# A vision block on eight cores: rest keys summed on VectorE, token means by products, the root on ScalarE

**Profiler page.** The page is one execution under the profiler, slowest core; times in us unless marked ns, Lnnn a source line. Parts: engine busy times, 40 slices in busy tenths (PEclk is TensorE's granted clock), DMA queues, the critical chain, the costliest instruction groups (busy, mean ns, idle before and its releaser), DMA issues.

```text
span 93.8 us, 2621 instructions; the slowest of 8 cores (88.6 to 93.8 us)
## 1 busy us (share of the span) xinstructions
PE 79.2 (84%) x904; PEld 61.2 (65%) x904; DVE 55.0 (59%) x134; ACT 38.0 (41%) x73; POOL 39.8 (42%) x61
## 2 busy tenths in 40 slices
PE   2996941999997946999959999989968799999980
PEld 2973721689785934766638888748955577777740
DVE  4019998231029798689979991651699447123130
ACT  2300000051028859968495945022372945222300
POOL 6939970001772599989959873000032100000000
PEclk9999997555599999999999999999999999999999
DMA  0969999997000000049491389708932000000003
GB/s 6 276 173 285 289 284 356 357 337 288 22 3 0 7 3 7 3 113 92 99 138 12 98 203 259 314 28 202 202 56 9 0 0 0 0 0 0 0 0 126
DMA packets 6417, 10.91 MB, mean 116 GB/s; under 512 B 1701, under 2 KB 4870, under 8 KB 5894
## 3 DMA queue, kind: packets, MB, share of 16 engines
q1 hardware_dynamic: 6406, 10.76, 44.2%
HBM read 8.36 MB, written 2.40 MB: 115 GB/s over the span
## 4 chain that ended last, share of the span: by engine, by line
PE 66%; DVE 15%; issue 5%; DMA 5%; ACT 5%; SPq 1%; DVEq 0%; ACTq 0%
PE bank L488 14%; PE bank L631 9%; PE bank L640 8%; DVE pos L1017 7%; DMA small<-in_small 5%; PE bank L402 4%; PE bank L606 4%; PE bank L448 3%; PE bank L596 3%; PE bank L564 3%; PE bank L381 3%; PE bank L526 2%; PE bank L514 2%; PE bank L413 2%; PE bank L422 2%
## 5 line engine op out<-in xcount | busy, mean ns | idle before, releaser
L488 PE MATMUL bank<-front,alpha_diag 128*128 128x288 f32 (+1 forms) x60 | 13.1, 366 | 1.1 <-DVE sums L1003 1.1
L488 PEld LDWEIGHTS bank<-front,alpha_diag 128*128 128x128 f32 x60 | 10.4, 190 | 5.1 <-issue 2.9
L911 POOL TENSOR_TENSOR rstd<-var,half_pow 96x3 f32<-96x3 f32 x3 | 2.6, 851 | 23.8 <-DVE var L1064 14.0
L951 POOL TENSOR_SCALAR front<-u 128x648 f32<-128x648 f32 x10 | 9.7, 969 | 3.2 <-ACT u L794 1.7
L1112 DVE SCALAR_TENSOR_TENSOR front<-front,u 128x648 f32<-128x648 f32 x10 | 8.8, 901 | 1.2 <-POOL front L951 1.2
L1017 DVE TENSOR_SCALAR pos<-small 128x36 f32<-128x36 f32 x2 | 6.8, 3447 | 4.3 <-DMA small<-in_small 4.3
L631 PE MATMUL bank<-xnT,w_up 128*128 128x288 f32 x32 | 8.8, 408 | 0.0
L799 ACT ACTIVATE front<-front 128x648 f32<-128x648 f32 x10 | 7.4, 744 | 3.3 <-DVE front L1112 3.1
L640 PE MATMUL bank<-gT,w_down 128*128 128x288 f32 x32 | 8.7, 406 | 0.0
L1081 DVE TENSOR_TENSOR acc<-bank,rb 128x288 f32<-128x288 f32 x8 | 3.7, 458 | 8.3 <-PE bank L631 8.2
L848 ACT ACTIVATE gT<-acc,hid_bias 128x288 f32<-128x288 f32 x8 | 4.3, 535 | 9.3 <-DVE acc L1081 9.3
(11 more groups left out here) (127 smaller groups left out, 142.7 us busy)
## 6 DMA issues: line engine op xcount, KB each, us to landing
front<-in_front SPq DMA_DIRECT2D x6, 272.0 KB, 5.9
w_exp<-in_w_exp SPq DMA_DIRECT2D x1, 1028.0 KB, 12.4
up_scratch<-half_up SPq DMA_DIRECT2D x2, 514.0 KB, 7.6
w_exp<-up_scratch SPq DMA_DIRECT2D x4, 257.0 KB, 4.8
w_con<-in_w_con SPq DMA_DIRECT2D x1, 1024.0 KB, 14.9
down_scratch<-half_down SPq DMA_DIRECT2D x4, 256.0 KB, 6.0
w_con<-down_scratch SPq DMA_DIRECT2D x4, 256.0 KB, 4.8
w_attn<-in_wqk SPq DMA_DIRECT2D x1, 512.0 KB, 8.5
```

The costliest lines, as they stand in the source:

```text
L488: ins = pe.matmul(held[PART_BANK[x]][:, PART_AT[x]:PART_AT[x] + width], alpha_diag[:, hg, x * NF + f, :], n[:, c % NBUF, x * MAIN:x * MAIN ...
L951: pool.tensor_scalar(n[:, c % NBUF, :], u[:, c % UBUF, :], 1.0, ROUND, ALU.mult, ALU.add).then_inc(rounded, 1)
```

**Starting point.**

| | us |
|---|---|
| median of 3 runs (lowest, highest) | 96.35 (95.49, 101.95) |
| the profiled execution, time | 95.41 |
| its span, core 0, the slowest | 93.8 |
| shortest span of a core (core 3), clock 1.000 | 88.6 |
| TensorE / VectorE / ScalarE / GpSimd busy, core 0 | 79.2 / 55.0 / 38.0 / 39.8 |
| mean granted TensorE clock, core 0 | 0.945 |

**Computes.**

```python
h = patchify(images, 16) @ W_proj.T + b_proj + pos_emb        # 64 images x 36 tokens, width 256
x = layernorm(h)
q, k, v = x @ Wq.T + bq, x @ Wk.T + bk, x @ Wv.T + bv         # 16 heads of 16
sim = (q @ k.T) / sqrt(16) / (abs(temperature) + 0.1)
scores = sum(alpha[head, f] * sin(2 * pi * sim / freq[f] + phi[head, f]) for f in range(5))
w = sigmoid(scores); w = w / (w.sum(-1) + 1e-10)
o = (w @ v) @ Wo.T + bo
h = h + layernorm(o) * gamma + beta
x = layernorm(h) @ W_exp + b_exp                              # 256 -> 1024
x = gelu(butterfly(x, up_weights) + up_bias)                  # 10 stages of 2x2 mixing
out = h + butterfly(x, down_weights) @ W_con + b_con + down_bias
```

**Modification.** VectorE multiplies the rest keys' sines by alpha and adds them in SBUF, and TensorE sums the two wide parts only; the second head group sums in banks of its own. The token means come from products with a constant matrix, the centring from a subtraction, the deviation from a root on ScalarE and a reciprocal on VectorE. The diagonal matrices and ten growth products move from GpSimd to ScalarE and VectorE; the output bias moves from TensorE to ScalarE. The second normalisation takes its mean from row sums and subtracts it after the transposes. The orders of loads, stores and engine lists change with it, and the four fractions of the value products are put between other work.

```diff
@@ banks of the second half's sums, and the accumulation on TensorE
-        held = banks[BANKS - 2:]
+        held = banks[BANKS - 2:], banks[4:6]
...
-                if c == NF:
-                    pe.wait_ge(sums_kept, 2)
-                for x in (0, 1, 2):
-                    width = min(MAIN, COLS - x * MAIN)
-                    ins = pe.matmul(held[PART_BANK[x]][:, PART_AT[x]:PART_AT[x] + width],
-                                    alpha_diag[:, hg, x * NF + f, :], n[:, c % NBUF, x * MAIN:x * MAIN + width],
-                                    start=(f == 0 and x < 2), stop=(f == NF - 1), skip_group_check=True)
+                if c == NF:
+                    wait_drained(pe, "fold", 1, 0)
+                    wait_drained(pe, "fold", 0, 1, 1)
+                for x in range(2):
+                    ins = pe.matmul(held[hg][x][:, 0:MAIN], alpha_diag[:, hg, x * NF + f, :],
+                                    n[:, c % NBUF, x * MAIN:(x + 1) * MAIN],
+                                    start=(f == 0), stop=(f == NF - 1), skip_group_check=True)
@@ VectorE: the rest keys' sums in SBUF
+            def sum_rest(c):
+                hg, f = divmod(c, NF)
+                dve.wait_ge(sin_ready, c + 1)
+                at = (hg * UPARTS + 2) * NF + f
+                alpha = col["alpha"][:, at:at + 1]
+                if f == 0:
+                    ins = dve.tensor_scalar(rest_sum[:, hg, :], n[:, c % NBUF, 2 * MAIN:], alpha, None, ALU.mult)
+                else:
+                    dve.wait_ge(rest_summed, c)
+                    ins = dve.scalar_tensor_tensor(out=rest_sum[:, hg, :], in0=n[:, c % NBUF, 2 * MAIN:], scalar=alpha,
+                                                   in1=rest_sum[:, hg, :], op0=ALU.mult, op1=ALU.add)
+                ins.then_inc(rest_summed, 1)
@@ first normalisation: TensorE, ScalarE, VectorE
-                for k in range(EC):
-                    wait_drained(pe, "tok", k)
-                    for ek in range(EC):
-                        ins = pe.matmul(tiles[ek][:, 0:TOKENS], cen[:, int(ek != k), :], h0[:, k, :],
+                for k in range(EC):
+                    wait_drained(pe, "tok", k)
+                    ins = pe.matmul(b[:, 0:TOKENS], averages[:, :], h0[:, k, :], start=(k == 0), stop=(k == EC - 1))
...
-                    for tt in range(NT):
-                        ins = pe.matmul(b[0:TT, tt:tt + 1], sq[:, k, tt * TT:(tt + 1) * TT], mean_col[:, :],
+                    ins = pe.matmul(b[:, 0:TOKENS], averages[:, :], sq[:, k, :], start=(k == 0), stop=(k == EC - 1))
...
+                drain(act.activation(std[:, :], b[:, 0:TOKENS], ACT.Sqrt, bias=eps[:, 0:1]), "var")
...
+                ins = dve.tensor_tensor(hc[:, ek, :], h0[:, ek, :], b[:, 0:TOKENS], ALU.subtract)
...
+                wait_drained(dve, "var")
+                dve.reciprocal(rb[:, :], std[:, :]).then_inc(rb_ready, 1)
@@ GpSimd: two alpha products, the first inverse deviation and ten growth products leave it
-            for hg in range(HG):
-                diagonal_alphas(hg)
-            inv_stds(0)
-            for h in ("up_low", "down_high"):
-                for r in range(HALF):
-                    grow(h, r)
@@ ScalarE: the second half's diagonal matrices; VectorE: the first half's
+                for x in range(UPARTS * NF):
+                    at = UPARTS * NF + x
+                    ins = act.activation(alpha_diag[:, 1, x, :], ident, ACT.Identity, scale=col["alpha"][:, at:at + 1])
...
+                dve.tensor_tensor(alpha_diag[:, 0], ident.unsqueeze(1).to_broadcast([P, UPARTS * NF, P]),
+                                  alphas.to_broadcast([P, UPARTS * NF, P]), ALU.mult).then_inc(alpha_ready[0], 1)
@@ order of VectorE (front, end of the chain)
+            averaging()
             dve.wait_ge(loaded["small"], 16)
             positions()
-            centring()
             constants()
+            diagonal_alphas()
+            ones_columns()
             for ek in range(EC):
                 keep_tokens(ek)
-            ones_columns()
             for ek in range(EC):
                 keep_centred(ek)
-            token_variances()
+            for h in ("up_low", "down_high"):
+                for r in range(HALF):
+                    grow(h, r)
+            inverse_deviations()
...
-            drain_v((0, 1, 2, 3))
+            sum_rest(6)
+            sum_rest(7)
+            drain_v((0, 1))
+            sum_rest(8)
+            drain_v((2, 3))
+            sum_rest(9)
@@ order of the loads and stores
+            load("up_low", factors["up_low"][:, :], t["up_low"])
             load("wqk", w_attn[:, 0:2], t["wqk"])
+            load("down_high", factors["down_high"][:, :], t["down_high"])
             load("wvo", w_attn[:, 2:4], t["wvo"])
-            load("up_low", factors["up_low"][:, :], t["up_low"])
-            load("down_high", factors["down_high"][:, :], t["down_high"])
...
-            sp.wait_ge(up_stored, 16 * 2)
-            for g in range(DIAG):
-                sp.dma_start(w_exp[g * SPAN:(g + 1) * SPAN, :, :].rearrange("p b e -> p (b e)"), up_rows[g])\
-                  .then_inc(loaded["up_back"], 16)
             for g in range(DIAG):
                 wait_drained(sp, "fold", 1, g)
             for g in range(DIAG):
                 sp.dma_start(down_rows[g], half_down[g * SPAN:(g + 1) * SPAN, :, :].rearrange("p b e -> p (b e)"))\
                   .then_inc(down_stored, 16)
+            sp.wait_ge(up_stored, 16 * 2)
+            for g in range(DIAG):
+                sp.dma_start(w_exp[g * SPAN:(g + 1) * SPAN, :, :].rearrange("p b e -> p (b e)"), up_rows[g])\
+                  .then_inc(loaded["up_back"], 16)
@@ TensorE: the output bias leaves it (ScalarE spreads it), and the end of the kernel
-            def out_bias_row():
-                for tt in range(NT):
-                    pe.matmul(o_tile(tt), ones_row[:, :], row_bo[:, :], start=(tt != 1), stop=False,
+                act.activation(banks[turn["o", i][0]][0:TT, 0:tiles * E].rearrange("p (a e) -> p a e", a=tiles),
+                               row_bo[:, :].unsqueeze(1).to_broadcast([TT, tiles, E]), ACT.Identity)\
...
-            fold_down("down_low", [("down", g) for g in range(DIAG)])
-            pe.wait_ge(h1_ready, NT)
-            for ek in range(EC):
-                turn_residual(ek)
-            for tt in range(NT):
-                ln_turn(tt)
-            spread_rstd("rb2", 2)
+            spread_mean()
+            turn_residual()
...
-            for m in range(3):
+            for m in range(2):
+                hidden(m)
+            pe.wait_ge(loaded["down_back"], 16 * DIAG)
+            pe.wait_ge(grow_step["down_low"], HALF)
+            pe.wait_ge(oc_ready, NT)
+            fold_down("down_low", [("down", g) for g in range(DIAG)])
+            spread_rstd("rb2", 2)
+            for m in (2, 3):
                 hidden(m)
@@ VectorE: mean of the second normalisation from row sums, and its subtraction
+                dve.scalar_tensor_tensor(out=mean2[:, :], in0=scaled_sum[:, :], scalar=1.0 / E, in1=hb_mean[:, :],
+                                         op0=ALU.mult, op1=ALU.add).then_inc(mean2_ready, 1)
...
+                dve.tensor_tensor(xnT1[:, ek, :], b[:, 0:TOKENS], mean_rows[:, :], ALU.subtract).then_inc(x1_ready, 1)
```

More of the change, by code:

```diff
@@ L92, in turn_order @@
 def turn_order():
-    front = [("tok", ek) for ek in range(EC)] + [("hc", ek) for ek in range(EC)]
-    front += [("k", 0), ("var",), ("q", 0), ("rb",), ("k", 1), ("q", 1)]
+    front = [("tok", ek) for ek in range(EC)]
+    front += [("mu",), ("var",), ("k", 0), ("q", 0), ("k", 1), ("q", 1)]
     names = [(name, i % 6) for i, name in enumerate(front)]
[L97 to L106, removed]
+    names += [(("s", 0, 0), 4), (("s", 0, 1), 5), (("v",), 3), (("vr",), 0), (("s", 1, 0), 1), (("s", 1, 1), 2)]
+    names += [(("fold", 0, r, g), (4, 5, 1, 2)[g]) for r in range(2) for g in range(DIAG)]
+    names += [(("fold", 1, g), (4, 0, 1, 2)[g]) for g in range(DIAG)]
+    names += [(("o", 0), 6), (("o", 1), 7), (("hbT", 0), 1)]
+    names += [(("val", hg, vp), (0, 2, 3, 1)[2 * hg + vp]) for hg in range(HG) for vp in range(2)]
+    names += [(("oT", 0), 4), (("hbT", 1), 0), (("oT", 1), 5), (("ub",), 2), (("up", 0, 0), 3), (("bT",), 1)]
+    names += [(("up", 0, 1), 0), (("up", 1, 0), 4), (("up", 1, 1), 5), (("mean",), 1), (("hT", 0), 3), (("hT", 1), 0)]
+    names += [(("m1", 0), 2), (("m1", 1), 4)] + [(("down", g), (6, 7, 5, 1)[g]) for g in range(DIAG)] + [(("rb2",), 3)]
+    names += [(("m1", m), (0, 5, 1, 2, 4, 3)[m - 2]) for m in range(2, NB)]
     order = {}
     for name, bank in names:
-        order[name] = (bank, sum(b == bank for b, _ in order.values()))
+        order[name] = (bank, sum(b == bank and other[0] != "o" for other, (b, _) in order.items()))
     return order
@@ L151, in build @@
         h1 = sb("h1", TT, NT, E)
-        xn = sb("xn", TT, NT, E)
+        oc_sum = sb("oc_sum", TT, NT)
```

(156 more changed lines are left out.)

225 lines of the change are left out of this document (108 added, 117 removed).

**Effect.** The edit saved 3.6% of the run time.

The changed kernel takes 91.80 us (median of 4 runs, 91.42 to 96.74) against 95.92 us before (94.76 to 101.95), 4.1 us less by the medians. The ratio is 0.9637, with a 95% interval of 0.9533 to 0.9741: faster by 3.6%, 3.5 us. Each kernel here has executions in which cores are given a lower clock and the time is longer (101.95 and 96.74 us are such); the medians count them and the ratios do not. The forecast was 84.5 us, with 81.5 to 88.5 as its range.

A forecast was written before the change was run, and what follows sets the result against it. One engine after another binds: VectorE at the front, TensorE in the chain of sines, after the change VectorE and GpSimd there. 7.5 + 3 + 1.5 - 0.5 = 11.5 us off 95.5 to 96.35 gives 84.5 us, range 81.5 to 88.5.

The forecast's parts named there:

- The reading in the forecast: Front: VectorE's two 36-column position additions, 6.81 us, are held up by GpSimd's two alpha products beside them.
- The smaller failed step: Front, up to the first normalisation's inverse deviation: ready at 18.5 to 19.5 us instead of 26.52, 7.5 us gained.
- The clock: Front: about half of the 7.5 us gain is the clock that a core with a long idle lost.
- The larger failed step: Chain of sines: TensorE loses 3.4 us of 72-column products and the bias products, VectorE and GpSimd then bind; 3 us gained.
- The end: Second normalisation: transposes of centred rows go, 1.5 us gained; reload of the folded up matrix may give 0.5 us back.
- The way to the other side: Front and chain: late growth loads, idle low-clocked TensorE, VectorE's shared queue cost 13 us, giving 98 us; slower: 0.02.

**Why the direction was right and the size wrong.**

The forecast said faster, at 84.5 us. It is faster, at 91.80. Forecast were 11.5 us off; 4.1 came. Two steps failed, the front's and, larger, the chain's. The forecast was worked out on the slowest core. Between the slowest cores of the two runs the front gave 6.4 us of the 7.5 forecast, and the chain of sines took 3.8 us more where 3 less were forecast.

- **Main cause of the gain: the alpha products left GpSimd.** The reading in the forecast was right: VectorE's two additions of 36 columns took 3.4 us each because they stood still for as long as GpSimd's products of 1920 columns ran. With the alpha products put back on GpSimd, and all else changed, the kernel takes 95.36 us against 95.9 before; with the alpha products moved alone, 93.27 us against 96.24. So this one move is worth 3.0 to 3.6 us by the medians and 2.5 or more by the runs that the ratios count, of the 3.5 to 4.1 that came. The Trainium skill, "SBUF — State Buffer", section "Who interferes with whom", says that VectorE in its two-port modes and GpSimd share a port pair, and that whoever issues first has it for the whole instruction while the other is fully blocked. The trace agrees in kind: an addition took 3447 ns and the product beside it 3396 ns. Which of the two issued first, and in which mode the additions ran, it does not show. ScalarE made half the matrices in 4.49 us beside VectorE's additions, which took 0.39.
- **The smaller failed step: 7.5 us at the front, with new means and root as a gain.** I put the inverse deviation at 18.5 to 19.5 us; it is there at 21.00. With the old means and power, and only the alpha products moved, it is there at 19.35. The 288-column reciprocal takes 1.95 us; the forecast wrote down no term for it, and I had about half a microsecond in mind. The growth products on VectorE, counted at 2.4 us in all, kept it waiting for 1.5 us after the deviation was there. The forecast also set its own products beside the trace's count of the old ones: by the trace's count the mean products went from eight to four and not to two, the variance products from twelve to four. In the middle of the eight cores the new means, root and growth, with the order of loads that came with them, cost 1.2 to 1.5 us in either setting of the alpha products. A copy in the reciprocal's place gave 1.0 us back in the whole time. The Trainium skill, "VectorE: DVE Perf Modes", section "First, the fixed hardware budget", says that this engine's reciprocal divides iteratively, with a repeat count of 8. That agrees in kind: a copy of the same size took 0.30 us here, 6.5 times less.
- **The clock: half right.** I gave half of the front's gain to it, by one core. There eight centring products took 4.18 us at a granted clock of 0.50; with the alpha products moved alone they took 2.18 us at 1.00, so the clock was worth 2.0 us in that piece. On the slowest core the first scores came at 29.50 us, on the first one at 24.32, both in the same run before the change; the forecast used the slowest. After the change all eight lie between 22.4 and 23.4 us. The core with full clock before the change (span 88.6 us) gained nothing (89.1 after). And TensorE now idles for 2.74 us ahead of the scores. On the slowest core the clock is 0.52 from 23.1 to 29.7 us, and its second scores start at 29.84, where the first core to reach them, at a clock of 1.00, starts at 26.74. Three of the eight cores idle as long there and keep the full clock, so the idle time alone is not shown as the cause.
- **The larger failed step: 3 us off the chain of sines.** It became 2.3 us longer (30.0 against 27.7 from first scores to values, medians of the cores). That VectorE would take over from TensorE as the engine ahead was right, but I added up busy times. What set the pace was a ring of waits: with five sine buffers, GpSimd's rounding of a step needs the rest sum of four steps before the one that VectorE has in hand, and that sum stood behind VectorE's fraction. Four operations of 0.85, 0.36, 0.28 and 0.73 us then run one after the other, with the gaps between them 2.33 us a step, while TensorE was busy for 5.02 of 9.10 us. With the sums one step earlier, the values start 1.8 us earlier. With the rest sums given back to TensorE they start 3.5 us earlier, the chain is 1.2 us shorter than before the change (26.5 against 27.7), and the kernel takes 89.01 us, 2.8 less than with the whole change. So the 2.3 us are 3.5 lost by the sums on VectorE and 1.2 gained by all the rest. That the rest gave 1.2 and not 3 was not taken apart. One thing bears on it: with the alpha products moved alone, and every sum still on TensorE, the chain was 30.6 us, 2.8 longer than before, with stops of TensorE of 2.5 to 4.4 us that the profile gives no reason for. So an earlier front was in part lost again behind it whichever engine made the sums. The part that the change is named after makes the kernel slower.
- **The end: about right.** Forecast were 1.5 us off by the second normalisation and 0.5 back by the reload, 1.0 in sum; measured were 1.0 (36.1 against 37.1 us from values to end, medians). Behind the fold of the up bias, where the normalisation lies, 1.3 us went (29.1 against 30.4); ahead of it the stretch from the values grew from 6.2 to 7.0 us. No run separates these causes. The reload behind the down stores, which I gave 0.5 us, cost 0.6 on a single core of the changed kernel. It becomes a wait of up to 2.1 us when the chain ends sooner, and vanishes when it is put ahead of the stores.
- **The way to the other side** that I named, TensorE idle ahead of the scores with a low clock behind it, and value drains and sums in one queue of VectorE, was in part real: the idle time was 2.74 us, the low clock came on five of eight cores, and TensorE waited for a value drain, 0.81 us on the slowest core. All that is small against the 13 us I gave it.

**What to carry to other kernels.**

Small work of VectorE that lasted as long as an instruction of GpSimd beside it was a wait here, and moving GpSimd's work paid; undoing that alone took back nearly the whole gain, and doing it alone gave most of it. When work moves to another engine, follow which buffer it now frees and where it stands in the new engine's list: here a sum of 0.28 us behind the wrong instruction turned a pipeline into a ring of 2.33 us a step, and busy times did not show that. Before a longer chain is laid to one cause, look at the same stretch in a run without it: with the alpha products moved alone and the sums still on TensorE, the chain was as long. When the spans of the cores differ, take an expected gain from all of them, since a gain read on the slowest holds only for that one.

**What the runs showed of the hardware.**

- A VectorE reciprocal of 128x288 took 1946 ns, a copy of that size 0.30 us, a sum of 72 columns with two inputs 279 to 294 ns on the changed kernel's slowest core.
- Fifteen ScalarE activations of 128x128 with a column as scale took 4.49 us, 0.30 apart (386 ns for one); one VectorE product of 1920 columns took 2.15 us, and one of GpSimd 3.4.
- TensorE stopped for up to 3.06 us within a run of small products, with nothing in the profile that it waited for. In each kernel that shows such stops on all eight cores they fall after the same product of its list; unexplained.
- With the same 2.74 to 2.76 us of idle time ahead of the same products, five cores were granted 0.50 at some time between 20.4 and 30 us and three kept 1.00.
